# Three products ahead of the last one-hot stage, other units for the batch path, folds of 1 MB, and part of the late products on GpSimd

### What is the reference?

```python
B, F, E = 512, 32, 64
e = jnp.stack([tbl_f[ids[:, f]] for f in range(F)], axis=1)        # tables of 1000 to 125000 rows
row_idx, col_idx = np.triu_indices(F, k=1)                         # 496 pairs
p, q = e[:, row_idx, :], e[:, col_idx, :]
z = jnp.einsum('bpe,fpe,bpf->bp', p, kernel, q)                    # kernel: 64 x 496 x 64
h = jnp.concatenate([z, dense_ctx], axis=1)                        # 496 + 16 = 512
h = jnp.maximum(h @ W_top1 + b_top1, 0.0)
h = jnp.maximum(h @ W_top2 + b_top2, 0.0)
y = h @ W_top3                                                     # all fp32
```

### What does the change do?

- `plan`: the last one-hot stage (J = 3) is put behind the first three blocks; it reuses PSUM buffer 0 once block 0's product has been made. Blocks after it take the buffers one further (`buffer_of`).
- Units of the batch path: quad (0, 1) at J = 2, 3, 4, 10, 12, 14 takes the place of quad (6, 7) at J = 10 to 15. The number of units stays 16. Quad (0, 1) is not gathered but looked up by one-hot, so its rows are made by transposing its factors back on TensorE ("back") and copying them to `quads` on ScalarE.
- Folded work: 15 rounds instead of 13 (60 fold blocks instead of 52, and 32 instead of 40 blocks of the other kinds but batch), so 31 sums instead of 33. A round is folded by one DMA of 1 MB instead of two of 0.5 MB, once all its four products are there.
- The first block of each folded round with J of 13 or more is copied from PSUM to `prod` by ScalarE ("carry") and multiplied there by GpSimd ("multiply"), not by VectorE. These are 8 blocks.
- At the start ScalarE runs a tiny copy, which makes it load its table before the first bytes are there; 15 warming matmuls instead of 20; `ident` and `sel` are loaded earlier.

```diff
-FIRST_WARM, HALF_WARM = 20, 12
+FIRST_WARM, HALF_WARM = 15, 12
-FOLD_US, FOLDED_US, FOLD_LATE_US = 1.25, 6.5, 1.5
+FOLD_US, FOLDED_US, FOLD_LATE_US = 1.25, 8.0, 1.0
+CARRY_US, MULTIPLY_US = 1.1, 2.5
+MOVED_FROM, MOVED_TO = 13, NJ
-ROW_QUADS = [(4, 5), (6, 7)]
-BATCH_FROM = {(4, 5): 6, (6, 7): 10}
+ROW_QUADS = [(0, 1), (4, 5)]
+BATCH_AT = {(0, 1): (2, 3, 4, 10, 12, 14), (4, 5): tuple(range(6, NJ))}
-WHOLE = [((6, 7), 9)]
+WHOLE = []
-FOLD_QUADS = [q for q in QUADS if q not in ROW_QUADS and q != QUADS[-1]] + [(6, 7)]
+FOLD_QUADS = [q for q in QUADS[:-1] if q != (4, 5)]
-        if J >= FOLD_FROM:
+        if J >= FOLD_FROM - 1:
             late += single
+def moved_blocks():
+    return [r.blocks[0] for r in sorted(rounds(), key=lambda r: r.blocks[0])
+            if r.folded and MOVED_FROM <= blocks()[r.blocks[0]].J < MOVED_TO]
+def last_hot_at():
+    return next(n for n, b in enumerate(blocks()) if b.J == HOT_STAGES[-1])
+def buffer_of(n):
+    return (n + (n >= last_hot_at())) % NU
...
-    for J in HOT_STAGES:
+    for J in HOT_STAGES[:NU]:
         turn()
+        if J - 1 in ROW_QUADS[0]:
+            steps.append(("back", J - 1))
+            pe += TURN_US
...
+                elif what == "multiply":
+                    pool.wait_ge(carried, moved.index(n) + 1)
+                    pool.wait_ge(split_in[FOLD_QUADS.index(quad_of(block[n].m))], 8 * 16)
+                    pool.tensor_tensor(product_of(n), product_of(n), half_of_quad(n), ALU.mult).then_inc(multiplied, 1)
                 elif what == "fold":
-                    g, part = n
-                    r = all_rounds[g]
-                    pool.wait_ge(prod_ready, r.blocks[2 * part + 1] + 1)
-                    pool.dma_start(prod[:, r.slot % SLOTS, 2 * part:2 * part + 2, :],
-                                   prod[:, r.other % SLOTS, 2 * part:2 * part + 2, :],
-                                   accum_op=ALU.add).then_inc(folded[g], 16)
+                    r = all_rounds[n]
+                    wait_product(pool, r.blocks[-1])
+                    if r.blocks[0] in moved:
+                        pool.wait_ge(multiplied, moved.index(r.blocks[0]) + 1)
+                    pool.dma_start(prod[:, r.slot % SLOTS, :, :], prod[:, r.other % SLOTS, :, :],
+                                   accum_op=ALU.add).then_inc(folded[n], 16)
...
+            def back_out(i):
+                act.wait_ge(back_turned, i + 1)
+                act.copy(quads[:, 0, :, i * 2 * E:(i + 1) * 2 * E],
+                         u_ps[i][:, 0, :].rearrange("p (t c) -> p t c", t=TB)).then_inc(back_ready, 1)
...
+                if i == 0:
+                    act.wait_ge(zeros_ready, 1)
+                    act.copy(y_sb[:, 0:1], zeros[:, 0:1])
+            act.dma_start(ident[:, :], ident_d).then_inc(const_in, 16)
+            act.dma_start(sel_sb[:, :], sel).then_inc(const_in, 16)
...
+                elif what == "carry":
+                    act.wait_ge(u_ready, n + 1)
+                    wait_slot(act, product_slot(n))
+                    act.copy(product_of(n), u_ps[buffer_of(n)][:, :, :]).then_inc(carried, 1)
...
-                elif what == "block":
+                elif what == "block" and n not in moved:
                     kind, m, J, half = block[n]
                     dve.wait_ge(u_ready, n + 1)
...
                 elif what == "turn":
                     to = turn_ps(n)
-                    if rank[n] > NU:
+                    if n == HOT_STAGES[-1]:
+                        wait_product(pe, 0)
+                    elif rank[n] > len(HOT_STAGES):
                         pe.wait_ge(x_ready, rank[n])
...
+                elif what == "back":
+                    if n == 0:
+                        pe.wait_ge(const_in, 2 * 16)
+                    pe.wait_ge(x_ready, n + 1)
+                    for t in range(TB):
+                        last = pe.transpose(u_ps[n][:, 0, t * P:(t + 1) * P], factor[:, n, t * P:(t + 1) * P],
+                                            ident[:, :])
+                    last.then_inc(back_turned, 1)
```

More of the change, by code:

```diff
@@ L35 @@
 LOOKUP_US, LANDS_US, LANDS_LATE_US, FIRST_LOOKUP_US = 1.25, 2.7, 5.0, 5.6
-FIRST_HOT_US, HOT_STAGE_US, JOIN_US = 7.9, 5.2, 1.6
+FIRST_HOT_US, HOT_STAGE_US, JOIN_US = 6.5, 5.2, 1.6
 TURN_US, COPY_US = 0.7, 0.8
 BLOCK_US, SUM_US, SWITCH_US, PRODUCT_US, SIGNAL_US = 0.86, 0.86, 0.17, 1.15, 0.2
-FIRST_WARM, HALF_WARM = 20, 12
+FIRST_WARM, HALF_WARM = 15, 12
 REDUCE_US, BANK_US = 3.85, 0.7
-FOLD_US, FOLDED_US, FOLD_LATE_US = 1.25, 6.5, 1.5
+FOLD_US, FOLDED_US, FOLD_LATE_US = 1.25, 8.0, 1.0
+CARRY_US, MULTIPLY_US = 1.1, 2.5
 BURST_BLOCKS = 4
+MOVED_FROM, MOVED_TO = 13, NJ
 NEVER = 1e9
 QUADS = [(J, J + 1) for J in range(0, NJ, 2)]
-ROW_QUADS = [(4, 5), (6, 7)]
-BATCH_FROM = {(4, 5): 6, (6, 7): 10}
+ROW_QUADS = [(0, 1), (4, 5)]
+BATCH_AT = {(0, 1): (2, 3, 4, 10, 12, 14), (4, 5): tuple(range(6, NJ))}
 FOLD_FROM = 9
-WHOLE = [((6, 7), 9)]
+WHOLE = []
 RESTS = {b[1]: (a, b) for a, b in zip(QUADS[::2], QUADS[1::2])}
-FOLD_QUADS = [q for q in QUADS if q not in ROW_QUADS and q != QUADS[-1]] + [(6, 7)]
+FOLD_QUADS = [q for q in QUADS[:-1] if q != (4, 5)]
 Block = namedtuple("Block", "kind m J half", defaults=(0,))
@@ L104, in blocks @@
                 whole = J < FOLD_FROM or (q, J) in WHOLE
-                kind = "batch" if BATCH_FROM.get(q, NJ) <= J else "pairs" if whole else "fold"
+                kind = "batch" if J in BATCH_AT.get(q, ()) else "pairs" if whole else "fold"
                 if kind == "pairs":
@@ L230, in z_rows, with ahead_of @@
     return row
+def last_hot_at():
+    return next(n for n, b in enumerate(blocks()) if b.J == HOT_STAGES[-1])
+def buffer_of(n):
+    return (n + (n >= last_hot_at())) % NU
+def ahead_of(n):
+    at = n + (n >= last_hot_at()) - NU
+    if at == last_hot_at():
+        return "turn", HOT_STAGES[-1]
+    if at < 0:
+        return "turn", HOT_STAGES[n]
+    return "block", at - (at > last_hot_at())
 def chunk_edges():
@@ L260, in plan @@
     todo, pending, fresh, burst, folding = list(range(NJ)), [], [], 0, False
+    moved = moved_blocks()
     def act_until(until, last=-1):
@@ L289, in lookup, with due @@
             landed[J] = pool + (LANDS_LATE_US if folding else LANDS_US)
-    def fold():
+    def due():
         nonlocal pool, folding
[L293 to L298, removed]
+        what, n, begin = folds.pop(0)
+        pool_steps.append((what, n))
+        if what == "fold":
+            folding = True
+            pool = max(pool, begin) + FOLD_US
+            ready[n] = folded[n] = pool + FOLDED_US
+        else:
+            pool = max(pool, begin) + MULTIPLY_US
     def pool_until(until):
         while True:
-            begin = max(pool, folds[0][1]) if folds else NEVER
+            begin = max(pool, folds[0][2]) if folds else NEVER
             if begin <= next_lookup() and begin < until:
-                fold()
+                due()
             elif next_lookup() < min(begin, until):
@@ L366, in slot_free, with released @@
         while g not in folded:
-            fold()
+            due()
         return folded[g]
-    for J in HOT_STAGES:
+    def released(n):
+        what, before = ahead_of(n)
+        return product[before] if what == "block" else turned[before]
+    for J in HOT_STAGES[:NU]:
         turn()
+        if J - 1 in ROW_QUADS[0]:
+            steps.append(("back", J - 1))
+            pe += TURN_US
     for n in range(len(block)):
@@ L378, in plan @@
             turn()
-            if block[n].J in turned:
+            if is_hot(block[n].J):
+                turn_landed()
+            elif block[n].J in turned:
                 add_sums(max(0, len(pending) - 1), 1)
@@ L386, in plan @@
         steps.append(("block", n))
-        pe = max(pe, turned[block[n].J], product.get(n - NU, 0)) + BLOCK_US
-        dve = max(dve, pe, free) + PRODUCT_US
-        product[n] = dve + SIGNAL_US
+        pe = max(pe, turned[block[n].J], released(n)) + BLOCK_US
+        if n in moved:
+            act_until(pe)
+            act_steps.append(("carry", n))
+            act = max(act, pe, free) + CARRY_US
+            product[n] = act + SIGNAL_US
+            folds.append(("multiply", n, product[n]))
+        else:
+            dve = max(dve, pe, free) + PRODUCT_US
+            product[n] = dve + SIGNAL_US
         if block[n].kind == "batch":
@@ L394, in plan @@
             g = round_at[n]
-            if all_rounds[g].folded and block[n].half:
-                folds.append(((g, all_rounds[g].blocks.index(n) // 2), product[n] + FOLD_LATE_US))
             if n == all_rounds[g].blocks[-1]:
                 fresh.append(g)
-                if not all_rounds[g].folded:
+                if all_rounds[g].folded:
+                    folds.append(("fold", g, product[n] + FOLD_LATE_US))
+                else:
                     ready[g] = product[n]
@@ L515, in build @@
         turned = sem("turned")
+        back_turned = sem("back_turned")
```

(88 more changed lines are left out.)

### What does the profiler show before the change?

The page is one execution under the profiler, slowest core; times in us unless marked ns, Lnnn a source line. Parts: engine busy times, 40 slices in busy tenths (PEclk is TensorE's granted clock), DMA queues, the critical chain, the costliest instruction groups (busy, mean ns, idle before and its releaser), DMA issues.

```text
span 213.1 us, 4278 instructions
## 1 busy us (share of the span) xinstructions
PE 206.9 (97%) x1264; PEld 88.5 (42%) x1264; DVE 160.4 (75%) x164; ACT 145.7 (68%) x1057; POOL 118.8 (56%) x126
## 2 busy tenths in 40 slices
PE   7999998999999999999999999999999999999994
PEld 2355543333453535454453444444344333333441
DVE  0697548688888998989999987999899999801000
ACT  0555412101599796999999989999899999921313
POOL 4777877777777777887777787773113231100000
PEclk9999999999999999999999999999999999999999
DMA  5555956145128458399999999999996989600000
GB/s 159 175 168 170 299 119 178 28 94 159 32 42 264 124 134 261 73 193 282 243 272 295 248 285 229 217 233 215 225 200 136 185 173 201 126 0 0 0 0 0
DMA packets 14655, 34.28 MB, mean 161 GB/s; under 512 B 4141, under 2 KB 4401, under 8 KB 14505
## 3 DMA queue, kind: packets, MB, share of 16 engines
q0 software_dynamic: 6816, 16.79, 39.6%
q1 hardware_dynamic: 6152, 15.05, 22.8%
q10 hardware_dynamic: 1664, 2.18, 3.3%
HBM read 16.18 MB, written 0.00 MB: 76 GB/s over the span
## 4 chain that ended last, share of the span: by engine, by line
PE 68%; issue 11%; DVE 9%; DMA 5%; POOL 3%; ACT 2%; ACTq 1%; DVEq 0%
PE u_ps L888 21%; PE z_ps L920 11%; PE u_ps L596 7%; PE u_ps L872 6%; DVE prod L810 5%; DMA gathered<-in_tbl,ids_sb 5%; PE u_ps L843 5%; DVE early L810 3%; PE t_ps L852 3%; PE u_ps L883 3%; PE u_ps L933 2%; PE t_ps L819 2%; PE z_ps L843 2%; PE u_ps L835 2%; PE u_ps L878 2%
## 5 line engine op out<-in xcount | busy, mean ns | idle before, releaser
L739 ACT ACTIVATE early<-early 128x64 f32<-128x64 f32 x512 | 122.4, 246 | 3.8 <-DVE early L810 3.8
L739 ACT ACTIVATION_READ_ACCUMULATOR early<-early 128x1 f32 x512 | 98.2, 192 | 0.0
L889 PE MATMUL u_ps<-factor,k_sb 64*128 64x512 f32 x160 | 79.1, 612 | 0.0
L888 PE MATMUL u_ps<-factor,k_sb 64*128 64x512 f32 x160 | 78.7, 610 | 0.4 <-DVE early L810 0.4
L679 POOL DMA_INDIRECT gathered<-in_tbl,ids_sb x64 | 62.1, 970 | 19.5 <-issue 19.5
L810 DVE TENSOR_TENSOR prod<-u_ps,split 128x1024 f32<-128x1024 f32 x52 | 60.5, 1217 | 3.6 <-PE u_ps L889 2.9
L810 DVE TENSOR_TENSOR prod<-u_ps,factor 128x1024 f32<-128x1024 f32 x40 | 46.4, 1218 | 6.0 <-PE u_ps L889 6.0
L888 PEld LDWEIGHTS u_ps<-factor,k_sb 64*128 64x128 f32 x160 | 26.8, 186 | 44.6 <-issue 42.4
L687 POOL DMA_DIRECT2D prod<-prod x26 | 24.1, 927 | 31.9 <-DVE prod L810 31.4
L679 POOL DMA_INDIRECT quads<-in_tbl,ids_sb x32 | 32.7, 1023 | 12.1 <-issue 9.4
L810 DVE TENSOR_TENSOR early<-u_ps,quads 128x1024 f32<-128x1024 f32 x32 | 37.6, 1217 | 2.2 <-PE u_ps L872 2.2
(11 more groups left out here) (52 smaller groups left out, 133.8 us busy)
## 6 DMA issues: line engine op xcount, KB each, us to landing
prod<-prod POOLq DMA_DIRECT2D x26, 512.0 KB, 5.9
k_sb<-in_kern SPq DMA_DIRECT2D x9, 768.0 KB, 5.7
split<-factor SPq DMA_DIRECT2D x48, 64.0 KB
prod<-in_tbl ACTq DMA_DIRECT2D x8, 224.0 KB
early<-in_hot_ids SPq DMA_DIRECT2D x4, 256.0 KB, 4.4
swapped<-factor SPq DMA_DIRECT2D x8, 128.0 KB, 5.2
gathered<-in_tbl,ids_sb POOLq DMA_INDIRECT x64
w_sb<-in_w SPq DMA_DIRECT2D x1, 1024.0 KB
```

What stands on the lines that cost most here:

```text
L739: last = act.activation(one, one, ACT.Copy, accum_out=batch_z[:, 2 * (w % 2) + t, z:z + 1])
L888: pe.matmul(u[:, 0, :], k[0:E, :], factor[0:E, J, :], start=True, stop=True)
L889: last = pe.matmul(u[:, 1, :], k[E:P, :], factor[E:P, J, :], start=True, stop=True)
```

### How long did it take before?

| | before |
|---|---|
| time, median of 3 runs | 215.51 us (215.41 to 215.52) |
| profiled execution, its own time | 214.88 us |
| its span | 213.1 us |
| TensorE busy | 206.9 us (97%) |
| VectorE busy | 160.4 us (75%) |
| ScalarE busy | 145.7 us (68%) |
| GpSimd busy | 118.8 us (56%) |
| DMA | 34.28 MB |
| granted TensorE clock | full (1.00) |

### Did it help?

The kernel now needs 2.3% more time.

The changed kernel takes 220.42 us (219.34 to 220.8, 6 runs) against 215.45 us: 2.3% slower, ratio 1.0229 with a 95% interval of 1.0202 to 1.0257. The forecast was 211.5 us with a range of 208 to 216 us. The profiled execution has a span of 218.8 us, 5.7 us more than before.

The account below looks back on a forecast made before the run. VectorE's products with ScalarE's reductions pace about 75 to 148 us, TensorE elsewhere; start -0.5, sums -4.2, transposes +1.3 and waiting +1.4 make -2.0 us, late relief 2 us more: -4.0 us, so 211.5 us, range 208 to 216 us.

Parts of the forecast that it names:

- the strongest way to the other side: Folds of 1 MB on full DMA: products wait for slots, 15 rounds each about 0.5 us longer, near 219 us; slower 0.22.
- Four early sum rounds: Early, where TensorE paces: four sum rounds of 1.05 us go, two late ones come mostly elsewhere; 4.2 us saved.
- Two transposes and new waiting: Early: two transposes back of 0.66 us add 1.3 us, waiting around the last one-hot stage an estimated 1.4 us.
- The start: First one-hot stage: table load moved ahead removes TensorE's 0.5 us idle, no more, as the high half ends at 9.4 us.
- Late relief: Late: eight products, 9.7 us, leave VectorE, but TensorE already paces at 150 to 180 us; only 2 us credited.

### Why was the prediction wrong?

**The main cause.** The kernel with the change has one stop that the kernel before has not. The fold of one round (the DMA that adds one slot of `prod` to the other), 1 MB, is issued at 110.0 us and lands only after 14.3 us, with 1.5 MB of weights in the DMA queues beside it, and the sum behind it frees the slot that the next folded round must have. TensorE stands for 3.14 us, its granted clock falls to 0.65 in the 3 us from 126 us on, and VectorE and ScalarE run dry: with VectorE's products counted in order, 5.3 us are lost between products 69 and 73, of 5.7 us in the whole span. With the weights loaded from 44.6 us on instead, and nothing else changed, the same fold lands after 10.7 us, the wait and the slow clock are gone, and the time goes from 220.42 to 216.22 us, level with the kernel before (1.0014, 0.9983 to 1.0044). The kernel before gains nothing from the same move (215.38 us), so it isn't the weights as such but their meeting with a fold that has no slack.

**Where the slack went.** The weights are in the queues: without them a fold of 1 MB takes 10.7 instead of 14.3 us, and in the kernel before the half folds issued there take 8.2 and 8.5 instead of 12.7 and 13.0 us. The fold is of 1 MB: with that alone the kernel before takes 218.49 us and has a wait of 1.83 us at the same place, as its fold lands after 14.2 us and TensorE comes to the sum 12.4 us after the issue. And the changed kernel leaves that fold less time: TensorE comes to the sum 11.2 us after the issue (121.2 and 110.0 us), 1.2 us less, about as much as the wait is longer (3.14 instead of 1.83 us). Half of it is GpSimd, which is busy with a gather and issues the fold 0.9 us after its last product instead of 0.3 us; the other half is the new order of the rounds, by which TensorE comes to the sum 12.1 instead of 12.7 us after that product. This is read from the two profiles; neither part was run alone. The Trainium skill (DMA: Bandwidth & Descriptors, Queues, rings and completion order) says that each DMA engine serves the queue rows that have work in turn, packet by packet; by that rule a fold pays for whatever else is loaded during it, and the 14.3 against 10.7 us agree.

**The step that failed** was to put the latency of the folds at nothing in the sum and to keep it as a side risk. The prediction did name it as the strongest way to the other side: bigger folds on full DMA engines, each beginning only when its whole round is there, products waiting for slots, near 219 us. The end was right within 1.4 us (220.42 us), and that was partly luck: the 219 us were 0.5 us in each of 15 rounds on top of gains that did not come, while in fact the sums of 13 folded rounds had no wait, one had 3.1 us and one 0.8 us, and the 3.1 us brought a slow clock with them. It got too small a chance, 0.22 for slower. What could have been read beforehand: in the kernel before, half folds issued at 109 to 112 us already needed 12.7 to 13.0 us against a median of 5.9 us, in a ring where a slot is asked for again 12 to 14 products (14 to 16 us at the 4.6 us that four take there) later.

**Four early sum rounds, -4.2 us: nothing of them is left in the time.** This is the second step that failed. The claim was that TensorE paces where they lie. Three of the four lie before product 13 (about 3 us), and new work there used them up, as the next paragraph has it. The fourth lies behind 88 us, and there TensorE was not alone in pacing: from 90 to 105.5 us VectorE was already busy 14.89 and ScalarE 15.28 of 15.5 us, and VectorE has 15.48 us after the change. From product 13 to 57 both kernels need the same, 56.4 and 56.5 us.

**Two transposes and new waiting, +2.7 us: about 3.3 us.** The first product comes 4.2 us sooner, since three blocks now lie before the last one-hot stage, but by product 5 the kernel is 2.3 us behind and by product 13 level (+0.1 us), although three sums and the start gave about 3.2 us. What is seen of the cost: two transposes of 0.66 us; one wait of TensorE for ScalarE's copy of a factor, 1.52 instead of 0.73 us; and the three batch units that moved here, which take TensorE 1.9 to 2.1 us each where the two blocks of the kind that they replace take 1.7 us, together about 0.9 us by estimate. The prediction had nothing for these units. Between 34 and 40 us TensorE is busy 4.62 us where it was 5.77 us.

**The start, -0.5 us: -0.2 us.** The table load is off the path, but the low part then waits for the high part, which ends at 9.7 us where the prediction took 9.4 us from the kernel before.

**Late relief, -2 us: -1.4 us.** From product 73 to the end the kernel before needs 89.3 us and the changed one 87.9 us. With the eight moved products back on VectorE it is 88.6 us, but the times of the two kernels (221.59 and 220.42 us) lie within each other's intervals, so these 0.7 us are not shown. TensorE paces there, as was said: VectorE's busy time fell by 5.2 us from 150 to 180 us, and little of it shows in the time.

**A new wait that was not foreseen, +1.6 us.** Before product 61 TensorE waits 0.99 us for the gathers of a stage. They are issued by the same engine as the folds and share the DMA engines with them. With the weights early it was 1.56 us, so the weights aren't its cause. With each fold split in two halves it was gone, and product 61 came 1.0 us sooner: that much hangs on the folds of 1 MB or on where they stand among the gathers, which changed with them. In the kernel before, folds of 1 MB alone bring no such wait. The other 0.6 us stay open.

So with the stop taken out (the weights loaded early), the change is worth nothing: 216.22 us against 215.77 us for the kernel before in the same series.

### What carries over to other kernels?

Before an accumulating or any other transfer on the path is made larger and later, write down for each use of its buffer when it is issued, how long it takes in the busiest stretch (not its median), and when the buffer is asked for again; the smallest of these slacks decides, and one miss can cost more than all the small gains. Bulk loads that nobody waits for belong where DMA is idle: here 1.5 MB from 45 us on cost nothing, while at 105 us, beside a fold without slack, they cost 4.2 us. And a saving is only worth something on the engine that paces the stretch where it lies: to find that out, read which engines are idle there, window by window, in stretches as short as the saving is local. A count times a mean overstates the load, as instructions overlap: 52 products of 1217 ns filled 60.5 us of VectorE, 1.16 us each.

### What did the runs show of the hardware?

- A wait of 3.1 us on TensorE (121.2 to 124.3 us) took more than its length: the clock was granted at 0.78 from 123 to 126 us and at 0.65 from 126 to 129 us, and 5.3 us were lost in all. In the kernel before with folds of 1 MB a wait of 1.83 us was followed by the same: granted clocks of 0.89 and 0.54 in the windows from 120 and 123 us, the sum took 1.57 instead of 1.07 us, and 3.4 us were lost between products 69 and 73. A wait of 1.56 us (the changed kernel with the weights early) was not: the clock stayed at 1.00.
- Half the bytes did not land in half the time while the weights were being loaded: 0.5 MB issued at 110.93 us needed 12.4 us, 1 MB issued at 110.00 us needed 14.3 us. What else was in the queues mattered more: with the weights loaded elsewhere 1 MB issued at 110.05 us needed 10.7 us, and 0.5 MB issued at 110.1 us in the kernel before 8.2 us.
- A product of 128x1024 fp32 takes 2.6 us on GpSimd and 1.22 us on VectorE, and VectorE's hardly became longer while GpSimd multiplied (1217 ns before the change, 1220 ns for the 22 products that overlap one of GpSimd's). The Trainium skill (GPSIMD Engine Reference, Performance versus the Vector engine) has GpSimd about half as fast as VectorE in an fp32 add of two inputs; this multiply agrees, at a ratio of 2.1.
